# Start addresses in SBUF: wo at 128, the context at 352 and the MLP's inner layer at 224 behind a multiple of 2048

## The chip, the cores and the metric

The kernel runs on one core of a Trainium2 chip. The metric is device time in microseconds of one execution; the times below are the median of three runs and the time of the one execution that the profiler recorded.

## What is computed

64 sequences x of 64 tokens and 256 features attend to 64 sequences ctx, in three steps:

- a first block with small convolutions: both inputs are normalised per row, projected with 64 x 64 matrices (Wn, Wm, Wl), softmax(Mn^T Mm) weighs Ml, and Wo(...) + x follows;
- two layers of cross-attention with 16 heads of 128, kv_in being ctx:

```python
qh = (q_in @ wq + bq).reshape(b, q_len, H, K)
kh = (kv_in @ wk + bk).reshape(b, t, H, K)
vh = (kv_in @ wv + bv).reshape(b, t, H, K)
kh = jnp.concatenate([kh, jnp.broadcast_to(bias_k, (b, 1, H, K))], axis=1)
vh = jnp.concatenate([vh, jnp.broadcast_to(bias_v, (b, 1, H, K))], axis=1)
logits = jnp.einsum('bqhk,bthk->bhqt', qh, kh) / scale
weights = jax.nn.softmax(logits, axis=-1)
ctx = jnp.einsum('bhqt,bthk->bqhk', weights, vh).reshape(b, q_len, H * K)
return ctx @ wo + bo
```

  where q_in is the layer norm of x and the result is added to x;

- an MLP: x + gelu(layer_norm(x) @ w_fc1 + b_fc1) @ w_fc2 + b_fc2, with an inner layer of 1024.

All of it is fp32 to the outside. The large products are made of three fp32r matmuls each: every operand is split into a high part (rounded to fp32r) and a low part (the rest), and the kernel adds high x high, high x low and low x high.

## The kernel before

The 4096 tokens are cut into 8 blocks of 512. The first stage (the small block) works through 32 pairs of sequences. Then come 2 layers x 8 blocks, each block in 8 slots: four groups of four heads, two slots a group. The slot with the number U runs, on TensorE and in this order, `logits(U)` (line 1174, operands k_sb and q_sb), `values(U - 1)` (line 1189, v_sb and pt_sb), six projections of the coming group (line 1077, the helper `three`: two chunks of features x three products, 36 matmuls of 512 columns) and `output(U - 1)` (line 1205): for two pairs of sequences and four heads the three products of the context with wo, 24 matmuls of 256 columns. Behind the last slot of a block `finish` (line 1215) adds the bias rows. The MLP follows with `m_fc1` (line 1077 again) and `m_fc2` (line 1248), 96 matmuls of 256 columns a block. The order is written out by hand for each engine, with semaphores between them.

Of `output`, cx_hi and cx_lo are the stationary operands, 128 x 128, loaded afresh for each matmul, and w_hi_o and w_lo_o the moving ones:

```python
for n, (a, b) in enumerate(((hi, w_hi["o"]), (hi, w_lo["o"]), (lo, w_hi["o"]))):
    ins = e.matmul(ps_o[ph][:, D * i:D * i + D], a[:, i, P * hh:P * hh + P], b[:, hg, D * hh:D * hh + D],
```

In `m_fc2` the stationary operands are g_hi and g_lo, and the moving ones w2 lie in the groups 2 and 3 of w_hi_q and w_lo_q. In the projections the stationary operand is the weight (queries, keys, first MLP layer) or the context input c (values), the moving one h, c or the value weights.

ScalarE writes cx_hi out of PSUM (line 694), VectorE cx_lo (line 912), ScalarE q, k and v (lines 622, 626, 630). The transposed probabilities reach pt_sb by eight DMAs a slot from s_sb on SyncE's queue. GpSimd splits weights and writes k's bias column.

Where a tile lies is decided by `Space.put`: it hands out addresses one behind the other, at multiples of 2048 bytes per partition for tiles whose size is one, at multiples of 64 for others. The space begins at 16512; w_hi_q is at 18432, w_hi_o at 116736, w_lo_o at 133120, q_sb at 149504, k_sb at 161792, v_sb at 172032, s_sb at 180224, cx_hi at 184320, cx_lo at 188416, h and c from 192512, pt_sb at 217088, the small tiles behind it up to 227792. The tiles of the first stage (names in z_) lie over q_sb to cx_lo, those of the MLP (g_, last_, b2_bc) over the weights of k and v.

Of the kernel before, what the change touches and what calls it, by code (L numbers as in the profile page):

```python
# [15 lines left out]
F32 = mybir.dt.float32  # L16
F32R = mybir.dt.float32r
# [4 lines left out]
P = 128  # L22
BATCH, Q, D = 64, 64, 256
H, K, F = 16, 128, 1024
LAYERS = 2
TOK = 512
BLOCKS = BATCH * Q // TOK
PAIRS = TOK // P
DC = D // P
HG = 4  # L30
GROUPS = H // HG
KEYS = Q + 1
FT = F // P
EPS = 1e-5
SCALE = float(K) ** -0.5
ZPAIRS = BATCH // 2
ZX, ZS, ZL = 8, 6, 4
ZAHEAD = 8
ALL = LAYERS * BLOCKS

PRM = 5 * H + 2 * DC
# [11 lines left out]
def place(idx):  # L53
    return PLACE[idx // HG % GROUPS][idx % HG]
# [80 lines left out]
def build(nc, x, ctx, ctx_t, zw, zb, weights, rows, bo, b2, out):  # L135
    base = (nc.sbuf_base + 63) // 64 * 64
    sp = Space(nc, base)

    w_hi, w_lo, w_raw, w_at = {}, {}, {}, {}
    PIECE = DC * HG * K  # L140
    for n in "qkvo":
        w_hi[n], w_at[n] = sp.put("w_hi_" + n, [P, GROUPS, PIECE], F32R)
        w_lo[n], lo_at = sp.put("w_lo_" + n, [P, GROUPS, PIECE], F32R)
        w_raw[n], _ = sp.put("w_raw_" + n, [P, GROUPS, PIECE], F32, lo_at)
    q_sb, shared_at = sp.put("q_sb", [P, 6, TOK])
    k_sb, _ = sp.put("k_sb", [P, HG, 2 * PAIRS, KEYS])
    v_sb, _ = sp.put("v_sb", [P, PAIRS, HG * K])
    s_sb, _ = sp.put("s_sb", [P, 2 * HG, KEYS])

    cx_hi, _ = sp.put("cx_hi", [P, 2, HG * P], F32R)  # L150
    cx_lo, _ = sp.put("cx_lo", [P, 2, HG * P], F32R)
    shared_end = sp.at
    h_hi, _ = sp.put("h_hi", [P, DC, TOK], F32R)
    h_lo, h_at = sp.put("h_lo", [P, DC, TOK], F32R)
    h_raw, _ = sp.put("h_raw", [P, DC, TOK], F32, h_at)
    c_hi, _ = sp.put("c_hi", [P, DC, TOK], F32R)
    c_lo, _ = sp.put("c_lo", [P, DC, TOK], F32R)
    x_st, x_at = sp.put("x_st", [P, PAIRS, D])
    x_t, _ = sp.put("x_t", [P, DC, TOK], F32, x_at)
    kv_st, kv_at = sp.put("kv_st", [P, PAIRS, D])  # L160
    ct_st, _ = sp.put("ct_st", [P, DC, TOK], F32, kv_at)

    pt_sb, _ = sp.put("pt_sb", [P, 2 * HG, Q])
    ident, _ = sp.put("ident", [P, P])
    rows_sb, _ = sp.put("rows_sb", [P, K])
    pbt_sb, _ = sp.put("pbt_sb", [P, TOK], F32R)
    bw_sb, _ = sp.put("bw_sb", [P, D], F32R)
    bw_f, _ = sp.put("bw_f", [H + 1, D])
    lmat, _ = sp.put("lmat", [P, H, H + 1])
    pb_sb, _ = sp.put("pb_sb", [P, PAIRS, H + 1])  # L170
    prm, _ = sp.put("prm", [P, 2, PRM])
    small, _ = sp.put("small", [P, 3, 2 * HG])
    mx, sm, rc = small[:, 0, :], small[:, 1, :], small[:, 2, :]
    st6, _ = sp.put("st6", [P, PAIRS, 6])
    mv, _ = sp.put("mv", [P, PAIRS, 2])
    rstd, _ = sp.put("rstd", [P, PAIRS])
    mhalf, _ = sp.put("mhalf", [P, PAIRS])
    assert sp.at <= nc.sbuf_usable_end, (sp.at, nc.sbuf_usable_end)

    def parameter(which, layer):  # L180
# [5 lines left out]
    zs = Space(nc, shared_at)  # L186

    z_wt, _ = zs.put("z_wt", [P, 4, P])
    z_xn, _ = zs.put("z_xn", [P, D])
    z_sn, _ = zs.put("z_sn", [P, D])  # L190
    z_mn, _ = zs.put("z_mn", [P, 2, D])
    z_mm, _ = zs.put("z_mm", [P, 2, D])
    z_s, z_s_at = zs.put("z_s", [P, ZS, D])
    z_w, _ = zs.put("z_w", [P, 4, P])
    z_x, _ = zs.put("z_x", [P, ZX, D])
    z_p, z_p_at = zs.put("z_p", [P, 2, 4, D])
    z_pt, _ = zs.put("z_pt", [P, 2, 2, D])
    z_v, _ = zs.put("z_v", [P, 2, 2, P])
    z_o, _ = zs.put("z_o", [P, 2, D], F32, w_at["o"] + 3 * PIECE * 4)
    assert min(z_s_at, z_p_at) >= shared_at + HG * TOK * 4  # L200
    z_b, _ = zs.put("z_b", [P, 4])
    z_c, _ = zs.put("z_c", [P, 1])
    z_st6, _ = zs.put("z_st6", [P, 2, 6])
    z_mv, _ = zs.put("z_mv", [P, 2, 2, 2])
    z_rs, _ = zs.put("z_rs", [P, 2, 2])
    z_nmx, _ = zs.put("z_nmx", [P, 2, 2])
    z_sum, _ = zs.put("z_sum", [P, 4])
    z_rc, _ = zs.put("z_rc", [P, 4])
    assert zs.at <= shared_end

    g_hi, _ = sp.put("g_hi", [P, FT, TOK], F32R, w_at["k"])
    g_lo, _ = sp.put("g_lo", [P, FT, TOK], F32R, w_at["k"] + 16384)
    g_raw, _ = sp.put("g_raw", [P, 4, TOK], F32, w_at["v"])
    b2_bc, _ = sp.put("b2_bc", [P, D], F32, w_at["v"] + 8192)

    last_hi, _ = sp.put("last_hi", [P, 2, HG * P], F32R, w_at["v"] + 16384)
    last_lo, _ = sp.put("last_lo", [P, 2, HG * P], F32R, w_at["v"] + 20480)

    def context(U):
        return (last_hi, last_lo) if U == LAST - 1 else (cx_hi, cx_lo)  # L220
# [58 lines left out]
    with nc.Block() as block:  # L279
# [3 lines left out]
        def _(e):  # L283

            def load_piece(n, group, stage):
                src = weights[4 * stage + "qkvo".index(n)].rearrange("p (g c) -> p g c", g=GROUPS)
                e.dma_start(w_raw[n][:, group, :], src[:, group, :]).then_inc(w_ld[n][group], 16)
# [7 lines left out]
            def z_load(i):  # L295
                e.dma_start(z_x[:, i % ZX, :], xp[i]).then_inc(z_ld[i % ZL], 16)
                e.dma_start(z_s[:, i % ZS, :], cp[i]).then_inc(z_ld[i % ZL], 16)
# [21 lines left out]
            def z_store(i):  # L319
                e.wait_ge(S.z_outd, i + 1)  # L320
                e.dma_start(sp_pairs[i], z_o[:, i % 2, :]).then_inc(z_so[i % 2], 16)
# [11 lines left out]
            for i in range(ZL, ZAHEAD):  # L333
# [3 lines left out]
                z_load(i)  # L337
            for i in range(ZPAIRS):
                if i == 10:
# [7 lines left out]
                z_store(i)  # L347
                if i + ZAHEAD < ZPAIRS:
                    e.wait_ge(S.z_mvd, i + ZAHEAD - ZL + 1)
# [7 lines left out]
            for k in range(2):  # L357
                e.wait_ge(z_so[k], 16 * ZPAIRS // 2)
            load_piece("o", 3, 0)
# [117 lines left out]
        def _(e):  # L477
# [28 lines left out]
            def bias_columns(n):  # L506

                ge(e, S.qk_done, 2 * n)
                layer, head = n // (BLOCKS * GROUPS), HG * (n % GROUPS)
                e.wait_ge(S.prm_ok, layer + 1)  # L510
                e.tensor_copy(k_sb[:, :, :, Q], parameter(2, layer)[:, head:head + HG].unsqueeze(2)
                              .to_broadcast([P, HG, 2 * PAIRS])).then_inc(S.bias_col, 1)
# [15 lines left out]
            def context_low(g):  # L528
                e.wait_ge(S.c_hi_ok, g + 1)
                e.tensor_tensor(c_lo[:], ct_st[:], c_hi[:].bitcast(F32), ALU.subtract).then_inc(S.c_ok, 1)  # L530

            for i in range(ZPAIRS):
                if i == 21:
# [4 lines left out]
                if i == 31:  # L538
                    context_low(0)
            e.wait_ge(S.z_outd, ZPAIRS)  # L540
            bias_columns(0)
# [27 lines left out]
        def _(e):  # L569
# [44 lines left out]
            def evac(use):  # L614
# [3 lines left out]
                if kind == "Q":  # L618
                    e.wait_ge(S.q_mm, idx + 1)
                    if idx == 0:  # L620
                        e.wait_ge(S.z_vmm, ZPAIRS)
                    e.activation(q_sb[:, place(idx), :], ps_pr[bank][:], ACT.Identity,  # L622
# [685 lines left out]
```

## Time and profile before

| | us |
|---|---|
| median of three runs | 2140.18 (2139.60 to 2142.26) |
| the profiled execution | 2138.78 |
| its span, from the first to the last instruction | 2137.0 |

| engine | busy us | share of the span | instructions |
|---|---|---|---|
| TensorE, matmuls | 2081.5 | 97% | 23371 |
| TensorE, weight loads | 1799.6 | 84% | 23371 |
| VectorE | 1006.2 | 47% | 1934 |
| ScalarE | 1048.9 | 49% | 1859 |
| GpSimd | 312.1 | 15% | 307 |

The time is measured around the span. Busy time is the union of an engine's instructions; matmuls are pipelined and their recorded durations overlap, so that the distance between the starts of two matmuls tells more than the duration of one. The chain that ended last is followed back from the last instruction, at each step to what released it. L1205 is line 1205 of the kernel. PE is TensorE, PEld its weight loads, DVE VectorE, ACT ScalarE, POOL GpSimd, SP SyncE.

### The profile page before, as it was taken

Reading aid. Unit: us, or ns where it says so; the run is one execution under the profiler, and the core shown is the slowest. Engines: PE = TensorE matmul, PEld = TensorE weight load, DVE = VectorE, ACT = ScalarE, POOL = GpSimd, SP = SyncE. Lnnn points to the kernel's source line nnn. Section 1 sums busy time; section 2 is a strip of 40 time slices with the busy share of each in tenths; the row PEclk is TensorE's granted clock in tenths of the full one; section 3 lists DMA queues with packets and bytes.
Section 4 is the critical chain, followed back from the end, with each engine's and each line's share of the span. In section 5 each row is a group of like instructions: output and inputs, shape, how many; then the busy total and the mean of one; then the engine's idle time right before and its main releaser. Section 6 shows DMA issues by size and latency. Waiting matters only on the chain.

```text
span 2137.0 us, 53985 instructions
## 1 busy us (share of the span) xinstructions
PE 2081.5 (97%) x23371; PEld 1799.6 (84%) x23371; DVE 1006.2 (47%) x1934; ACT 1048.9 (49%) x1859; POOL 312.1 (15%) x307
## 2 busy tenths in 40 slices
PE   7888999999999999999999999999999999999999
PEld 5666888888888888888888888888888888888888
DVE  6784444343434444434444444444443434355553
ACT  5776554444344444444544444444444444445554
POOL 6892310000000000001320000000000000011110
PEclk9999999999999999999999999999999999999999
DMA  5531122222222212223422222222222222233432
GB/s 163 161 82 59 31 49 51 51 51 51 51 51 47 52 44 51 50 50 109 128 70 51 50 50 51 50 50 51 50 50 51 51 51 51 55 77 102 119 99 69
DMA packets 447702, 140.28 MB, mean 66 GB/s; under 512 B 383052, under 2 KB 432618, under 8 KB 447466
## 3 DMA queue, kind: packets, MB, share of 16 engines
q1 hardware_dynamic: 447466, 136.83, 26.0%
q8 instruction: 185, 3.03, 0.6%
q14 instruction: 51, 0.42, 0.1%
HBM read 73.83 MB, written 29.36 MB: 48 GB/s over the span
## 4 chain that ended last, share of the span: by engine, by line
PE 91%; POOL 3%; ACT 2%; DVE 2%; issue 1%; SPq 0%; DMA 0%; ACTq 0%; POOLq 0%; DVEq 0%
PE ps_pr L1077 53%; PE ps_o L1205 17%; PE ps_c L1189 7%; PE ps_l L1174 6%; PE ps_o L1248 4%; ACT z_p L575 1%; PE ps_l L1036 1%; DVE g_lo L863 1%; PE ps_o L1069 1%; POOL z_xn L497 1%; DVE z_nmx L761 1%; POOL z_sn L498 1%; ACT z_pt L583 1%; PE ps_pr L1127 1%; POOL z_rs L493 0%
## 5 line engine op out<-in xcount | busy, mean ns | idle before, releaser
L918 DVE TENSOR_REDUCE small<-ps_l 128x8 f32<-128x520 f32 x128 | 89.5, 699 | 640.9 <-PE ps_l L1174 640.9
L694 ACT ACTIVATE cx_hi<-ps_c 128x512 fp32r<-128x512 f32 x254 | 150.9, 594 | 481.7 <-PE ps_c L1189 481.7
L1205 PE MATMUL ps_o<-w_hi_o,cx_hi 128*128 128x256 f32 x1016 | 288.9, 284 | 0.0
L1205 PE MATMUL ps_o<-w_lo_o,cx_hi 128*128 128x256 f32 x1016 | 287.4, 283 | 0.0
L1205 PE MATMUL ps_o<-w_hi_o,cx_lo 128*128 128x256 f32 x1016 | 287.1, 283 | 0.0
L626 ACT ACTIVATE k_sb<-ps_pr,prm 128x512 f32<-128x512 f32 x256 | 176.7, 690 | 174.2 <-PE ps_pr L1077 174.2
L1077 PE MATMUL ps_pr<-h_hi,w_hi_q 128*128 128x512 f32 x640 | 256.9, 401 | 3.3 <-ACT g_raw L645 2.2
L1077 PE MATMUL ps_pr<-h_lo,w_hi_q 128*128 128x512 f32 x640 | 249.9, 390 | 0.0
L1077 PE MATMUL ps_pr<-h_hi,w_lo_q 128*128 128x512 f32 x640 | 249.0, 389 | 0.0
L622 ACT ACTIVATE q_sb<-ps_pr,prm 128x512 f32<-128x512 f32 x256 | 176.7, 690 | 134.4 <-PE ps_pr L1077 134.4
L630 ACT ACTIVATE v_sb<-ps_pr 128x512 f32<-128x512 f32 x256 | 153.1, 598 | 142.7 <-PE ps_pr L1077 142.7
L1077 PE MATMUL ps_pr<-w_hi_v,c_hi 128*128 128x512 f32 x512 | 206.6, 404 | 0.0
L1205 PEld LDWEIGHTS ps_o<-w_hi_o,cx_hi 128*128 128x128 f32 x1016 | 194.5, 191 | 6.5 <-issue 2.1
L1077 PE MATMUL ps_pr<-w_lo_v,c_hi 128*128 128x512 f32 x512 | 200.0, 391 | 0.0
L1077 PE MATMUL ps_pr<-c_hi,w_hi_k 128*128 128x512 f32 x512 | 199.5, 390 | 0.0
L1077 PE MATMUL ps_pr<-c_hi,w_lo_k 128*128 128x512 f32 x512 | 199.2, 389 | 0.0
L1077 PE MATMUL ps_pr<-c_lo,w_hi_k 128*128 128x512 f32 x512 | 199.2, 389 | 0.0
L1077 PE MATMUL ps_pr<-w_hi_v,c_lo 128*128 128x512 f32 x512 | 199.2, 389 | 0.0
L1205 PEld LDWEIGHTS ps_o<-w_lo_o,cx_hi 128*128 128x128 f32 x1016 | 194.5, 191 | 4.0
L1205 PEld LDWEIGHTS ps_o<-w_hi_o,cx_lo 128*128 128x128 f32 x1016 | 194.4, 191 | 0.0
L912 DVE TENSOR_TENSOR cx_lo<-ps_c,cx_hi 128x512 fp32r<-128x512 f32 x254 | 158.7, 663 | 0.0
L1189 PE MATMUL ps_c<-pt_sb,v_sb 64*64 64x64 f32 x8192 | 148.7, 221 | 0.9 <-DMA pt_sb<-s_sb 0.9
(154 smaller groups left out, 3659.6 us busy)
## 6 DMA issues: line engine op xcount, KB each, us to landing
pt_sb<-s_sb SPq DMA_DIRECT2D x1024, 32.0 KB, 2.0
x_st<-x_scratch SPq DMA_DIRECT2D x41, 512.0 KB, 3.8
x_turned<-x_st SPq DMA_DIRECT2D x68, 128.0 KB, 3.0
x_t<-x_turned SPq DMA_DIRECT2D x17, 512.0 KB, 3.8
ct_st<-ctx_t SPq DMA_DIRECT2D x16, 512.0 KB, 4.0
x_scratch<-x_st SPq DMA_DIRECT2D x16, 512.0 KB, 3.0
w_raw_q<-weights SPq DMA_DIRECT2D x12, 512.0 KB, 5.2
z_x<-x SPq DMA_DIRECT2D x32, 128.0 KB, 2.2
```

Source lines behind the costliest of these rows:

```text
L497: e.tensor_scalar(z_xn[:], z_x[:, i % ZX, :], z_mv[:, par, 0, 0:1], z_rs[:, par, 0:1], ALU.subtract, ALU.mult).then_inc(S.z_norm_x, 1)
L622: e.activation(q_sb[:, place(idx), :], ps_pr[bank][:], ACT.Identity, bias=parameter(0, layer)[:, head:head + 1]).then_inc(S.q_ev, 1)
L626: e.activation(k_sb[:, idx % HG, :, 0:Q], ps_pr[bank][:].rearrange("p (a c) -> p a c", c=Q), ACT.Identity, bias=parameter(1, layer)[:, hea ...
L630: e.activation(v_sb[:, idx % PAIRS, :], ps_pr[bank][:], ACT.Copy).then_inc(S.v_ev, 1)
L694: e.activation(by_batch(context(U)[0], b), ps_c[b][:].rearrange("p (s q) -> p s q", q=Q), ACT.Copy).then_inc(S.cxhi_done, 1)
L912: e.tensor_tensor(lo, ps_c[b][:].rearrange("p (s q) -> p s q", q=Q), hi.bitcast(F32), ALU.subtract).then_inc(S.cxlo_done, 1)
L918: e.reduce_max(four(mx), logits, AX.X).then_inc(S.max_done, 1)
L1077: ins = e.matmul(dst, a, b, start=(n == 0), stop=(n == len(terms) - 1))
L1174: ins = e.matmul(ps_l[64 * b:64 * b + 64, i, KEYS * j:KEYS * j + KEYS], q_sb[:, place(HG * n + j), t:t + Q], k_sb[:, j, 2 * (p0 + i) + b, ...
L1189: ins = e.matmul(ps_c[b][64 * c:64 * c + 64, o:o + Q], v_sb[r, p0 + i, k:k + 64], pt_sb[r, HG * i + hh, :], start=True, stop=True, skip_gr ...
L1205: ins = e.matmul(ps_o[ph][:, D * i:D * i + D], a[:, i, P * hh:P * hh + P], b[:, hg, D * hh:D * hh + D], start=(hg == 0 and i == 0 and hh = ...
L1248: ins = e.matmul(ps_o[p // 2][:, D * (p % 2):D * (p % 2) + D], g[:, j, t], w, start=(j == 0 and n == 0), stop=(j == FT - 1 and n == 2))
```

## The change

Only addresses change. wo, high and low, begins 128 bytes behind a multiple of 2048 (116864 and 133248). ident, lmat and pb_sb fill the space behind it, the other small buffers go ahead of the weights. h, c, the staging tiles and pt_sb come next, then q_sb, v_sb, cx (its high part at 199008, its low part at 203104, both 352 behind a multiple of 2048), k_sb (at 207232, 384 behind a multiple), s_sb and the bias tiles. g_hi and g_lo move 224 bytes up from the multiples that they were at, g_raw and b2_bc 2048; the last slot's context, last_hi and last_lo, is at 352 as cx is. Of the first stage's tiles z_w moves into the fourth group of w_hi_v, and all others lie from q_sb's new address on. No instruction, semaphore or order of work is changed.

```diff
--- before.py
+++ after.py
@@ -34,6 +34,9 @@
 EPS = 1e-5
 SCALE = float(K) ** -0.5
 ZPAIRS = BATCH // 2
+
+
+W_OFF, OFF = 128, 224
 ZX, ZS, ZL = 8, 6, 4
 ZAHEAD = 8
 ALL = LAYERS * BLOCKS
@@ -136,20 +139,33 @@
     base = (nc.sbuf_base + 63) // 64 * 64
     sp = Space(nc, base)
 
+    rows_sb, _ = sp.put("rows_sb", [P, K])
+    prm, _ = sp.put("prm", [P, 2, PRM])
+    small, _ = sp.put("small", [P, 3, 2 * HG])
+    mx, sm, rc = small[:, 0, :], small[:, 1, :], small[:, 2, :]
+    st6, _ = sp.put("st6", [P, PAIRS, 6])
+    mv, _ = sp.put("mv", [P, PAIRS, 2])
+    rstd, _ = sp.put("rstd", [P, PAIRS])
+    mhalf, _ = sp.put("mhalf", [P, PAIRS])
+
     w_hi, w_lo, w_raw, w_at = {}, {}, {}, {}
     PIECE = DC * HG * K
+    WEIGHT = GROUPS * PIECE * 4
+    sp.at = (sp.at + 2047) // 2048 * 2048
     for n in "qkvo":
-        w_hi[n], w_at[n] = sp.put("w_hi_" + n, [P, GROUPS, PIECE], F32R)
-        w_lo[n], lo_at = sp.put("w_lo_" + n, [P, GROUPS, PIECE], F32R)
+        hi_at, lo_at = sp.at, sp.at + WEIGHT
+        if n == "o":
+            hi_at, lo_at = hi_at + W_OFF, lo_at + W_OFF
+        w_at[n] = hi_at
+        w_hi[n], _ = sp.put("w_hi_" + n, [P, GROUPS, PIECE], F32R, hi_at)
+        w_lo[n], _ = sp.put("w_lo_" + n, [P, GROUPS, PIECE], F32R, lo_at)
         w_raw[n], _ = sp.put("w_raw_" + n, [P, GROUPS, PIECE], F32, lo_at)
-    q_sb, shared_at = sp.put("q_sb", [P, 6, TOK])
-    k_sb, _ = sp.put("k_sb", [P, HG, 2 * PAIRS, KEYS])
-    v_sb, _ = sp.put("v_sb", [P, PAIRS, HG * K])
-    s_sb, _ = sp.put("s_sb", [P, 2 * HG, KEYS])
-
-    cx_hi, _ = sp.put("cx_hi", [P, 2, HG * P], F32R)
-    cx_lo, _ = sp.put("cx_lo", [P, 2, HG * P], F32R)
-    shared_end = sp.at
+        sp.at = lo_at + WEIGHT
+        if n == "o":
+            ident, _ = sp.put("ident", [P, P])
+            lmat, _ = sp.put("lmat", [P, H, H + 1])
+            pb_sb, _ = sp.put("pb_sb", [P, PAIRS, H + 1])
+            sp.at = (sp.at + 2047) // 2048 * 2048
     h_hi, _ = sp.put("h_hi", [P, DC, TOK], F32R)
     h_lo, h_at = sp.put("h_lo", [P, DC, TOK], F32R)
     h_raw, _ = sp.put("h_raw", [P, DC, TOK], F32, h_at)
@@ -161,20 +177,20 @@
     ct_st, _ = sp.put("ct_st", [P, DC, TOK], F32, kv_at)
 
     pt_sb, _ = sp.put("pt_sb", [P, 2 * HG, Q])
-    ident, _ = sp.put("ident", [P, P])
-    rows_sb, _ = sp.put("rows_sb", [P, K])
+    q_sb, shared_at = sp.put("q_sb", [P, 6, TOK])
+    v_sb, _ = sp.put("v_sb", [P, PAIRS, HG * K])
+
+    PART = 2 * HG * P * 4
+    cx_at = sp.at + W_OFF + OFF
+    cx_hi, _ = sp.put("cx_hi", [P, 2, HG * P], F32R, cx_at)
+    cx_lo, _ = sp.put("cx_lo", [P, 2, HG * P], F32R, cx_at + PART)
+    sp.at = cx_at + 2 * PART
+    k_sb, _ = sp.put("k_sb", [P, HG, 2 * PAIRS, KEYS])
+    s_sb, _ = sp.put("s_sb", [P, 2 * HG, KEYS])
     pbt_sb, _ = sp.put("pbt_sb", [P, TOK], F32R)
     bw_sb, _ = sp.put("bw_sb", [P, D], F32R)
     bw_f, _ = sp.put("bw_f", [H + 1, D])
-    lmat, _ = sp.put("lmat", [P, H, H + 1])
-    pb_sb, _ = sp.put("pb_sb", [P, PAIRS, H + 1])
-    prm, _ = sp.put("prm", [P, 2, PRM])
-    small, _ = sp.put("small", [P, 3, 2 * HG])
-    mx, sm, rc = small[:, 0, :], small[:, 1, :], small[:, 2, :]
-    st6, _ = sp.put("st6", [P, PAIRS, 6])
-    mv, _ = sp.put("mv", [P, PAIRS, 2])
-    rstd, _ = sp.put("rstd", [P, PAIRS])
-    mhalf, _ = sp.put("mhalf", [P, PAIRS])
+    shared_end = sp.at - 4096
     assert sp.at <= nc.sbuf_usable_end, (sp.at, nc.sbuf_usable_end)
 
     def parameter(which, layer):
@@ -191,7 +207,7 @@
     z_mn, _ = zs.put("z_mn", [P, 2, D])
     z_mm, _ = zs.put("z_mm", [P, 2, D])
     z_s, z_s_at = zs.put("z_s", [P, ZS, D])
-    z_w, _ = zs.put("z_w", [P, 4, P])
+    z_w, _ = zs.put("z_w", [P, 4, P], F32, w_at["v"] + 3 * PIECE * 4)
     z_x, _ = zs.put("z_x", [P, ZX, D])
     z_p, z_p_at = zs.put("z_p", [P, 2, 4, D])
     z_pt, _ = zs.put("z_pt", [P, 2, 2, D])
@@ -208,13 +224,13 @@
     z_rc, _ = zs.put("z_rc", [P, 4])
     assert zs.at <= shared_end
 
-    g_hi, _ = sp.put("g_hi", [P, FT, TOK], F32R, w_at["k"])
-    g_lo, _ = sp.put("g_lo", [P, FT, TOK], F32R, w_at["k"] + 16384)
-    g_raw, _ = sp.put("g_raw", [P, 4, TOK], F32, w_at["v"])
-    b2_bc, _ = sp.put("b2_bc", [P, D], F32, w_at["v"] + 8192)
-
-    last_hi, _ = sp.put("last_hi", [P, 2, HG * P], F32R, w_at["v"] + 16384)
-    last_lo, _ = sp.put("last_lo", [P, 2, HG * P], F32R, w_at["v"] + 20480)
+    g_hi, _ = sp.put("g_hi", [P, FT, TOK], F32R, w_at["k"] + OFF)
+    g_lo, _ = sp.put("g_lo", [P, FT, TOK], F32R, w_at["k"] + 16384 + OFF)
+    g_raw, _ = sp.put("g_raw", [P, 4, TOK], F32, w_at["v"] + 2048)
+    b2_bc, _ = sp.put("b2_bc", [P, D], F32, w_at["v"] + 10240)
+
+    last_hi, _ = sp.put("last_hi", [P, 2, HG * P], F32R, w_at["v"] + 16384 + W_OFF + OFF)
+    last_lo, _ = sp.put("last_lo", [P, 2, HG * P], F32R, w_at["v"] + 20480 + W_OFF + OFF)
 
     def context(U):
         return (last_hi, last_lo) if U == LAST - 1 else (cx_hi, cx_lo)
```

## Rows read from the trace of the kernel before

**Rows 1.** The page: busy time by engine; the chain that ended last.
```profile
PE 2081.5 (97%) x23371; PEld 1799.6 (84%) x23371; DVE 1006.2 (47%) x1934; ACT 1048.9 (49%) x1859; POOL 312.1 (15%) x307
...
PE 91%; POOL 3%; ACT 2%; DVE 2%; issue 1%; SPq 0%; DMA 0%; ACTq 0%; POOLq 0%; DVEq 0%
```

**Rows 2.** Stretches: us, busy us and count per engine, granted clock, DMA share, GB/s.
```profile
200.00:1958.00 1758.00, 1752.59 (x20177) 1521.65 (x20177) 773.92 (x1465) 819.56 (x1294) 143.19 (x142) 1.00 0.24 56
```

**Rows 3.** Waits of TensorE: us in total, times, longest us.
```profile
PE ps_o L1248 <- DVE g_lo L863: 6.6, 7, 1.6
```

**Rows 4.** The chain in order of time, one slot: start us, us, what, count.
```profile
1422.10 8.38 PE ps_pr L1077 x36
1430.48 2.87 PE ps_o L1205 x24
1433.35 1.08 PE ps_l L1174 x32
```

**Rows 5.** Timeline of TensorE, one burst: start us, us, line, tiles, count.
```profile
1416.53 0.28 PE L1205 MATMUL ps_o<-w_lo_o,cx_hi 128*128 128x256 f32 x1
...
1419.29 0.64 PE L1215 MATMUL ps_o<-bw_sb,pbt_sb 81*128 81x256 f32 x4
```

**Rows 6.** Timeline of TensorE in the MLP, line 1248.
```profile
2100.11 0.28 PE L1248 MATMUL ps_o<-w_hi_q,g_lo 128*128 128x256 f32 x1
...
2101.19 0.28 PE L1248 MATMUL ps_o<-w_hi_q,g_lo 128*128 128x256 f32 x1
```

**Rows 7.** Timeline of TensorE in a slot, line 1077 up to the burst.
```profile
1410.97 0.39 PE L1077 MATMUL ps_pr<-w_hi_v,c_hi 128*128 128x512 f32 x1
...
1416.41 0.28 PE L1205 MATMUL ps_o<-w_hi_o,cx_hi 128*128 128x256 f32 x1
```

**Rows 8.** Timeline of TensorE in the first stage, two passes each.
```profile
101.66 0.60 PE L1024 MATMUL ps_pr<-z_xn,z_wt 128*128 128x256 f32 x2
102.09 0.59 PE L1026 MATMUL ps_pr<-z_sn,z_wt 128*128 128x256 f32 x2
```

**Rows 9.** Timeline of TensorE at the head of another burst.
```profile
1002.31 0.28 PE L1205 MATMUL ps_o<-w_hi_o,cx_hi 128*128 128x256 f32 x1
1002.42 0.28 PE L1205 MATMUL ps_o<-w_lo_o,cx_hi 128*128 128x256 f32 x1
```

**Rows 10.** Weight loads by group: busy us, mean ns of one, idle before.
```profile
L1205 PEld LDWEIGHTS ps_o<-w_hi_o,cx_hi 128*128 128x128 f32 x1016 | 194.5, 191 | 6.5 <-issue 2.1
...
L1077 PEld LDWEIGHTS ps_pr<-h_lo,w_hi_q 128*128 128x128 f32 x640 | 120.2, 188 | 22.2
```

**Rows 11.** Matmuls by group: count, busy us, mean ns of one, idle before.
```profile
L1205 PE MATMUL ps_o<-w_hi_o,cx_hi 128*128 128x256 f32 x1016 | 288.9, 284 | 0.0
...
L1248 PE MATMUL ps_o<-w_hi_q,g_hi 128*128 128x256 f32 x256 | 73.0, 285 | 8.0 <-DVE g_lo L863 6.6 <-issue 1.4
...
L1205 PE MATMUL ps_o<-w_hi_o,last_lo 128*128 128x256 f32 x8 | 2.3, 283 | 0.0
```

**Rows 12.** The chain in order of time, in the MLP.
```profile
2025.81 2.14 DVE g_lo L863
...
2028.09 11.75 PE ps_o L1248 x96
2039.84 8.20 PE ps_pr L1077 x36
```

**Rows 13.** Line 1174: count, duration ns at least, median and most.
```profile
L1174 PE MATMUL ps_l<-k_sb,q_sb x4096: 220/222/271, 203.9 to 1934.8; 128*64 128x65 f32 x196
```

**Rows 14.** The page, groups of ScalarE: busy us, mean ns, idle before.
```profile
L626 ACT ACTIVATE k_sb<-ps_pr,prm 128x512 f32<-128x512 f32 x256 | 176.7, 690 | 174.2 <-PE ps_pr L1077 174.2
...
L622 ACT ACTIVATE q_sb<-ps_pr,prm 128x512 f32<-128x512 f32 x256 | 176.7, 690 | 134.4 <-PE ps_pr L1077 134.4
```

**Rows 15.** DMA issues: count, size of one, median us to landing.
```profile
w_raw_o<-weights SPq DMA_DIRECT2D x8, 512.0 KB, 5.1
```

**Rows 16.** Tile g_lo: count, duration ns at least, median and most.
```profile
L863 DVE TENSOR_TENSOR g_lo<-g_raw,g_hi x64: 669/693/2729, 1931.7 to 2123.2; 128x512 fp32r<-128x512 f32 x64
```

## The prediction

> **What bounds the kernel now.** I read the page from the top. The busy line says that TensorE works 97% of the span and no other engine more than half of it, and the chain that ended last runs 91% over TensorE [rows 1]. So the time is the length of TensorE's own stream. In the stretch from 200 to 1958 us, which holds both attention layers, TensorE is busy for 1752.6 of 1758 us at a granted clock of 1.00, the upper of its two levels, 2.4 GHz [rows 2]. There a nanosecond per matmul is a nanosecond of the time, and a wait of another engine is worth nothing unless TensorE stands behind it. TensorE's longest waits outside the first stage are 6.6 us in all, for the MLP's inner layer [rows 3].
>
> The chain in order of time shows what a slot is [rows 4]: 36 projection matmuls (line 1077), 24 of the output projection (line 1205), the logits, the values, one behind the other without a gap. Durations of single matmuls overlap, so I read **distances of starts**, the pitch, from the timeline:
> - output projection, 256 columns: from 1416.53 to 1419.29 us are 23 pitches, 0.120 us each [rows 5];
> - MLP's second matmul, 256 columns: from 2100.11 to 2101.19 us are nine, 0.120 us each [rows 6];
> - projections, 512 columns: from 1410.97 to 1416.41 us are 24, 0.227 us each [rows 7].
>
> 256 columns more cost 0.227 - 0.120 = 0.107 us. So a 256-column matmul has 0.107 us of streaming and 0.013 us of something that doesn't depend on its length. Is that something fixed? Two rows say that it needn't be. The first stage's plain fp32 matmuls of 256 columns are issued as two passes each at half the column rate, so that one pass fills the array as long as a 512-column fp32r matmul does; two passes take 102.09 - 101.66 = 0.43 us, 0.215 us each, a 128-column weight load with each as well [rows 8]. The extra is 0.002 us there and 0.013 us where SBUF is read at the full column rate. And at the head of one burst two output matmuls stand only 0.11 us apart (1002.31 and 1002.42), though the phases of their addresses are those of all others [rows 9]. The weight loads of line 1205 last 191 ns in the mean, those beside the 512-column stream 188 ns [rows 10]: something lengthens them where load and short matmul chase each other.
>
> **The change, part by part.** No instruction, wait, DMA or order changes; only start addresses do. I follow the allocator. Before, every operand of the fp32r matmuls starts at a multiple of 512 bytes in SBUF: weights, h, c, cx, g, pbt and bw. After, wo (the moving operand of line 1205) is at 128 modulo 2048 and cx (its stationary operand) at 352, so stationary minus moving is 224. The inner layer g (stationary in line 1248) is at 224, and its w2, in the q weights, stays at 0: 224 again. All projections keep phase 0 on both sides, and so do pbt and bw (line 1215).
>
> (1) Line 1205. It has 3 x 1016 + 24 = 3072 matmuls in 128 bursts of 24 [rows 11]. What a new phase does to the 0.120 us is shown by no row. Lower bound: streaming and the 0.002 us of the fp32 passes, 0.109 us, which saves 11 ns. Upper bound: as much again on top, 0.131 us, which costs 11 ns. I take an estimate of 0.113 us, the head of a burst: it is the only shorter pitch of this matmul that the rows show, 0.11 where starts are printed to 0.01, and between the two I lean to the steady value. Some 22 pitches of a burst are then 7 ns shorter, 0.154 us, and 128 bursts give **19.7 us**. All of it is on the path, as TensorE goes straight on from the burst to the logits [rows 4].
>
> (2) Line 1248. 3 x 256 = 768 matmuls [rows 11] in 8 bursts of 96; 95 pitches x 7 ns x 8 = **5.3 us**. The chain of the last stage passes through the burst and then through the next block's first layer [rows 12], so this counts whole. At the bounds it is 8.4 us either way.
>
> (3) What moves without a new relation in TensorE's full-rate stream: q, k, v, h, c, s, the tile pt_sb, ident, the small buffers. k now starts at 384 modulo 2048 instead of 0. Its rows are 260 bytes long, so its 32 slices start at as many phases already, and their 4096 matmul records last 220 ns at least and 222 in the median [rows 13]: nothing. ScalarE writes k, in rows of 260 bytes, in 690 ns and q, in rows of 2048, in 690 ns [rows 14]; so 224 and 352 on cx and g should cost ScalarE nothing, and its 49% [rows 1] would hide it. If that cover were gone, 10 ns on two evacuations a slot would be 2.6 us. The probabilities' DMA reads 128-byte pieces at steps of 260 bytes before and after. wo's eight loads land 128 bytes further on; each takes 5.1 us [rows 15] and is issued slots ahead of its use. z_w now lies in a part of wv that is loaded later; SP, GpSimd and VectorE have the same instructions in the same order. All of these: 0, with 1 us either way kept for the range.
>
> Sum: 19.7 + 5.3 = 25.0 us. The profiled execution took 2138.8 us (span 2137.0 and 1.8 around it); the median of the runs is 2140.2, 1.4 more. So 2138.8 - 25.0 = 2113.8 for a profiled execution and **2115.2** for the median. With the bounds of (1) and (2), 11 ns on 128 x 23 + 8 x 95 = 3704 pitches is 40.7 us: 2099.5 or 2180.9.
>
> The bound of 0.109 us has a counterpart in the notes. The Trainium skill, page "TensorE: Matmul & The Clock Gate", section "Back-to-back issue gap", puts the isolated gap of a warm matmul at columns / 2.4 GHz plus 2.5 ns, as an estimate 109 ns for 256 columns and 216 for 512. The fp32 pass agrees with it (215), the fp32r matmuls don't (120 and 227), and here the measurement decides; if the new phase brought the page's figure, the time would be some 2100 us.
>
> **The rivals.**
> *Nothing happens.* The extra 13 ns belong to the fp32r matmul, not to addresses. For it: they are the same for 512 columns and for 256, in lines 1205 and 1248, for loads of cx, g, h, c and weights; a collision could be expected to scatter. The slices of k show no difference between phases, though at half the column rate. And a 512-column matmul leaves the next load 0.107 us more time, so only what holds up the stream itself could show there. Against it: the fp32 pass with its 2 ns, and the head of the burst. Time: 2140.2, give or take 3.
> The Trainium skill, page "SBUF — State Buffer", section "Who interferes with whom", is on this side: TensorE has two independent SBUF read ports, one for the moving operand and one for weight loads, and never waits for another engine. By that rule addresses don't matter and the time stays at 2140. No two full-rate pairs of the kernel before differ in phase, so this trace doesn't test the rule.
>
> *Slower.* Two readers start together, the moving one at twice the load's pace. If they collide while they are in the same part of SBUF, equal phases collide at the start and then draw apart; with the stationary operand 224 bytes ahead the fast reader has to overtake the slow one in mid-load and may pay for longer. It decides as soon as overtaking costs more than the joint start. With 7 ns more instead of less it is 25 us more, 2165; at the bound 2181. For it speaks that loads are already longer beside the short stream (191 against 188 ns); no row has a pair of this shape.
>
> *Half of it.* The gain comes from the pair cx and wo alone (its 128 bytes matter): 2120.5; or from g alone: 2134.9. Both are faster all the same.
>
> *The gain is taken back.* A slot shrinks by 0.15 of 13.4 us; the next engine is ScalarE at half load, so none becomes the bound. In the last stage a VectorE subtraction takes 2.14 us [rows 12] instead of 0.69 in the median [rows 16], and TensorE waits for it; a shift of some hundred ns can lengthen or remove that in each of 7 blocks: 1 or 2 us in all.
>
> **How the numbers follow.** Faster, in full or by half: 0.46, with 2115 as its value and 2100 to 2135 as its own range. Nothing: 0.40. Slower: 0.14. "Same" is within 0.2%, 4.3 us, about what a measurement of this kernel can tell from no change. The range takes in the two large cases, from 2100, the lower bound, to 2147; what it leaves out is most of the slower case.
>
> **What would show it.** Right: the pitch of lines 1205 and 1248 falls from 0.120 to about 0.113 us, while line 1077 stays at 0.227 and line 1215, whose phases are unchanged, at 0.120; the chain's pieces of 24 shrink from 2.87 to about 2.72 us, those of 96 from 11.75 to 11.1; the weight loads of line 1205 go from 191 to 188 ns. Wrong: 0.120 us everywhere, or more at lines 1205 and 1248; or a change in logits, values or projections, where I expect none.

## The result and the profile after

Seven runs of each kernel on the same chip: 2141.49 us before (2139.60 to 2142.51), **2133.39 us** after (2132.67 to 2134.39), ratio 0.9964 [0.9954, 0.9975]. The change saves 8.1 us by the medians, 0.4%: a third of the 25 us that were forecast. Below, line numbers are those of the new kernel, 16 higher than before.

The page, busy time and chain (answers to [rows 1]):

```profile
PE 2078.0 (97%) x23371; PEld 1792.3 (84%) x23371; DVE 1006.5 (47%) x1934; ACT 1049.2 (49%) x1859; POOL 312.0 (15%) x307
...
PE 91%; POOL 3%; ACT 2%; DVE 2%; issue 1%; SPq 0%; DMA 0%; ACTq 0%; POOLq 0%; DVEq 0%
```

The bound is the same: TensorE's own stream, and 3.5 us less of it busy. The chain in order of time, one slot (answers to [rows 4]; start us, us, what, count):

```profile
803.53 8.41 PE ps_pr L1093 x36
811.94 2.80 PE ps_o L1221 x24
814.74 1.08 PE ps_l L1190 x32
```

The burst of 24 is 2.80 us instead of 2.87. But the projections ahead of it, whose operands kept their phase, take 8.41 instead of 8.38. The timeline shows both in starts of matmuls (answers to [rows 5] and [rows 7]):

```profile
803.80 0.40 PE L1093 MATMUL ps_pr<-w_lo_v,c_hi 128*128 128x512 f32 x1
...
806.11 0.39 PE L1093 MATMUL ps_pr<-w_hi_v,c_lo 128*128 128x512 f32 x1
...
811.55 0.39 PE L1093 MATMUL ps_pr<-h_hi,w_lo_q 128*128 128x512 f32 x1
811.78 0.28 PE L1221 MATMUL ps_o<-w_hi_o,cx_hi 128*128 128x256 f32 x1
811.89 0.28 PE L1221 MATMUL ps_o<-w_lo_o,cx_hi 128*128 128x256 f32 x1
...
814.46 0.28 PE L1221 MATMUL ps_o<-w_hi_o,cx_lo 128*128 128x256 f32 x1
```

A pitch is the distance between the starts of two matmuls, a burst the unbroken run of one group of them. From 803.80 to 806.11 us are ten pitches of 0.231 us, from there to 811.55 us 24 of 0.227: a projection run starts slow and settles. From 811.78 to 814.46 us are 23 pitches of 0.117 us. At full resolution, first start to last:

| | before | after | times 128 slots |
|---|---|---|---|
| 24 output matmuls, in 105 of 128 slots | 2.753 us | 2.686 us | -8.6 us |
| 36 projections | 8.064 us | 8.088 in 91 of 127 slots, 8.064 in most others | +2.3 us |

In the other 23 slots the first pitch of a burst is longer in both kernels, and these bursts shrink by about as much (in the mean of all 128, 2.768 and 2.702 us). Single pitches of the new burst go round 113, 116, 118 and 120 ns, where the old one had 114 and 119 at its head and 120 from there on; the new head is at 116 or 117. Logits (0.931 us) and values (0.943 us) didn't move. Weight loads of line 1221 fell to the length that they have beside 512 columns (answer to [rows 10]):

```profile
L1221 PEld LDWEIGHTS ps_o<-w_lo_o,cx_hi 128*128 128x128 f32 x1016 | 191.1, 188 | 4.2
```

The MLP in the chain (answers to [rows 12]), and TensorE's wait for it (answer to [rows 3]):

```profile
2021.88 2.19 DVE g_lo L879
2024.07 0.14 issue
2024.20 11.44 PE ps_o L1264 x96
2035.65 8.20 PE ps_pr L1093 x36
```

```profile
PE ps_o L1264 <- DVE g_lo L879: 7.3, 7, 1.6
```

The undisturbed bursts of 96 went from 11.467 to 11.163 us (five) or 11.271 us (two); together 1.9 us. The eighth burst, whose start is disturbed, took 12.993 and 12.998 us. The wait for g_lo grew from 6.6 to 7.3 us, so that the whole MLP is 1.5 us shorter.

The two profiled executions are only 4.9 us apart (2138.78 and 2133.89), and this is how they add up: the first stage of the new one took 1.2 us more (first logits at 205.17 instead of 203.94 us; the other profiles of the new layout have them anywhere from 203.78 to 206.72), the attention layers 4.7 us less, the MLP 1.5 us less. The attention layers would have saved some 6 us but for one place near their end. TensorE waits there for ScalarE's g_raw, 2.21 us before and 2.19 us after; behind that wait the stretches read (us, busy us and count per engine, granted clock, DMA share, GB/s), before and after:

```profile
1941.20:1945.60 4.40, 4.33 (x25) 3.71 (x26) 3.20 (x6) 4.27 (x9) 0.00 (x0) 1.00 0.22 37
```

```profile
1936.70:1941.00 4.30, 4.26 (x12) 3.35 (x13) 2.61 (x6) 3.16 (x5) 0.00 (x0) 0.60 0.23 38
1937.10:1940.30 3.20, 3.20 (x9) 2.50 (x8) 2.08 (x4) 2.25 (x5) 0.00 (x0) 0.50 0.24 41
```

In the execution after, the granted clock fell to 0.50, the lower level (1.2 GHz), for some three us behind the wait; the 0.60 is a mean with the upper level before and behind. The same 12 matmuls and the step behind them took 4.45 us (1936.74 to 1941.19) instead of 2.86 (1941.27 to 1944.13): 1.6 us. Without the 1.2 and the 1.6 the pair would differ by 7.7 us; the medians differ by 8.1.

### The profile page after: what moved, and what is told of

Read it like the earlier page. It is cut to its first block, busy times and chain, and to the rows that moved or that the text cites. A ratio compares the mean times of both kernels' runs of the same rounds, so it can differ in the third digit from the quotient of the medians.

```text
span 2132.1 us, 53985 instructions
## 1 busy us (share of the span) xinstructions
PE 2078.0 (97%) x23371; PEld 1792.3 (84%) x23371; DVE 1006.5 (47%) x1934; ACT 1049.2 (49%) x1859; POOL 312.0 (15%) x307
## 3 DMA queue, kind: packets, MB, share of 16 engines
q8 instruction: 185, 3.03, 0.6%
## 4 chain that ended last, share of the span: by engine, by line
PE 91%; POOL 3%; ACT 2%; DVE 2%; issue 1%; SPq 0%; DMA 0%; ACTq 0%; POOLq 0%; DVEq 0%
PE ps_pr L1093 53%; PE ps_o L1221 17%; PE ps_c L1205 7%; PE ps_l L1190 6%; PE ps_o L1264 4%; PE ps_l L1052 1%; ACT z_p L591 1%; PE ps_o L1085 1%; DVE g_lo L879 1%; POOL z_xn L513 1%; POOL z_sn L514 1%; PE ps_pr L1143 1%; DVE z_nmx L777 1%; ACT z_pt L599 1%; POOL z_rs L509 0%
```

## The experiments

Phase is short for a start address modulo some power of two: 2048 bytes in the kernels' layout, 256 where the runs below show that period. Two theories stood at the start. **A**: the pitch of a full-rate fp32r matmul depends on where its two operands start, relative to each other, in some period. **B**: only the start of the stationary operand, which is loaded as the weight, decides. Against both stands the rival that TensorE's operand addresses don't matter and the gain comes from what else moved. Twelve kernels tell them and their successors apart.

**e1: TensorE alone.** Bursts of 24 matmuls on one pair of tiles, one operand moved by 32 bytes from burst to burst. A setting is the columns, the stationary operand's start and the moving one's.

```diff
+    sweeps.append([(256, 32 * k, 0) for k in range(64)])
+    sweeps.append([(256, 0, 32 * k) for k in range(64)])
...
+    sweeps.append([(512, 32 * k, 0) for k in range(64)])
+    sweeps.append([(256, 32 * k, 32 * k) for k in range(16)])
```

> A bench of its own: it copies x to the output and computes nothing of the reference. Bursts of 24 fp32r matmuls, every one with a fresh load of its 128-column stationary operand, whose start address and that of the moving operand are swept in steps of 32 bytes (and 4): 256 columns with the stationary operand moved, 256 with the moving one moved, 512 with the stationary one moved, 256 with both moved alike. Theory A (the difference of the two phases decides, as the two readers of TensorE collide in SBUF): 120 ns a matmul at difference 0, about 117 at 224, the same curve whichever of the two is moved (mirrored), 120 for both moved alike. Theory B (the start of the weight load alone decides, modulo some small power of two): 120 at multiples of it and 117 off them, no effect of the moving operand's start, and 117 for both moved alike off the multiples. If the extra 13 ns were fixed, 120 everywhere. For 512 columns A and B both expect a change from 227 to about 223 at the same starts, unless the length matters.

Measured, from the timeline, one row a burst (start us, us): the distance of two starts over 24 is the pitch.

```profile
29.56 3.03 PE L51 MATMUL ps<-mv,st 128*128 128x256 f32 x24
32.43 3.00 PE L46 MATMUL ps<-mv,st 128*128 128x256 f32 x24
35.27 2.99 PE L51 MATMUL ps<-mv,st 128*128 128x256 f32 x24
38.10 2.98 PE L46 MATMUL ps<-mv,st 128*128 128x256 f32 x24
40.91 3.00 PE L51 MATMUL ps<-mv,st 128*128 128x256 f32 x24
43.76 3.04 PE L46 MATMUL ps<-mv,st 128*128 128x256 f32 x24
46.64 2.99 PE L51 MATMUL ps<-mv,st 128*128 128x256 f32 x24
49.46 3.00 PE L46 MATMUL ps<-mv,st 128*128 128x256 f32 x24
52.30 3.03 PE L51 MATMUL ps<-mv,st 128*128 128x256 f32 x24
...
228.50 2.89 PE L51 MATMUL ps<-mv,st 128*128 128x256 f32 x24
231.23 3.00 PE L46 MATMUL ps<-mv,st 128*128 128x256 f32 x24
...
483.29 5.64 PE L51 MATMUL ps<-mv,st 128*128 128x512 f32 x24
488.76 5.75 PE L46 MATMUL ps<-mv,st 128*128 128x512 f32 x24
494.35 5.76 PE L51 MATMUL ps<-mv,st 128*128 128x512 f32 x24
...
839.74 3.03 PE L51 MATMUL ps<-mv,st 128*128 128x256 f32 x24
842.61 3.03 PE L46 MATMUL ps<-mv,st 128*128 128x256 f32 x24
845.48 3.03 PE L51 MATMUL ps<-mv,st 128*128 128x256 f32 x24
```

At 29.56 us both operands start alike. The eight rows behind it move the stationary one by 32 to 256 bytes; the last has the first one's 3.03 us again, and the series goes on in that period. The row at 228.50 us has the moving operand at 192. The row at 483.29 us has 512 columns and equal phases, the next two 32 and 64 bytes. In the last three both moved together, and nothing changes. Steady pitches in ns, from the ninth start of a burst to the head of the next, over 16:

| moved by, bytes | 0 | 32 | 64 | 96 | 128 | 160 | 192 | 224 |
|---|---|---|---|---|---|---|---|---|
| stationary, 256 columns | 119.9 | 118.3 | 118.0 | 117.4 | 118.6 | 120.1 | 117.7 | 118.2 |
| moving, 256 columns | 120.0 | 117.8 | 117.8 | 119.9 | 118.8 | 117.3 | 113.3 | 118.3 |
| both | 119.9 | 119.9 | 119.9 | 119.9 | 119.9 | 119.9 | 119.9 | 119.9 |
| stationary, 512 columns | 227.2 | 233.2 | 233.4 | 233.9 | 233.4 | 233.4 | 229.0 | 232.8 |

A holds in the main: the pitch changes when one operand moves and stays when both move alike, with a period of 256 bytes. B falls: with the stationary operand at rest the pitch still changes, and moving it together with the other changes nothing. The rival falls too, since no other engine computes in this stream. Three things didn't fit A as I had it: the 224 of the change is worth 2 ns here and not 3, the two rows of 256 columns aren't mirror images, and 512 columns are best with equal phases, as the projections have them, instead of 4 ns shorter off them.

**e2: the new layout with every phase back at 0.** From here on `W_OFF, OFF` alone is edited, unless more is shown.

```diff
-W_OFF, OFF = 128, 224
+W_OFF, OFF = 0, 0
```

> The changed kernel with both offsets at 0: its order of tiles, but all fp32r operands at multiples of 512 again. Theory A and B: 120 ns at the output projection and the MLP's second matmul, the settling of the projections back at 8.064 us for 36 starts, time as before the change, 2141 us. Rival (the 24 ns more that most slots' projections take come from where k, q, v, h and c lie): 120 ns but 8.088 us in most slots, time 2144 us.

Measured: 2140.97 us, ratio 1.0001 [0.9991, 1.001]. The pieces of the chain are the old ones:

```profile
1409.84 8.38 PE ps_pr L1093 x36
1418.22 2.87 PE ps_o L1221 x24
```

What moved besides the two phases is worth nothing, within the 2 us of the interval, as the prediction's (3) said of it.

**e3: wo at 0, context and inner layer at 224.**

```diff
-W_OFF, OFF = 128, 224
+W_OFF, OFF = 0, 224
```

> The changed kernel with wo back at a multiple of 2048 and the context at 224: the difference is 224 as in the change. Theory A (difference) and B (start of the load): 116.7 ns in the output projection, time as with the change, 2133 us. Rival (wo's own 128 matters): 120 ns there, about 2140 us.

Measured: 2131.44 us, ratio 0.9954 [0.9937, 0.9971].

```profile
1405.53 8.39 PE ps_pr L1093 x36
1413.92 2.80 PE ps_o L1221 x24
```

Burst 2.685 us, projections 8.067. The burst needs the difference of 224 and not wo's own 128; and without the 128 the projections' loss is gone but for 3 ns.

**e4: wo and context both at 128.**

```diff
-W_OFF, OFF = 128, 224
+W_OFF, OFF = 128, 0
```

> The changed kernel with wo and the context both at 128 and the inner layer at 0: difference 0 everywhere. Theory A: 120 ns at both places, 2141 us. Theory B with a modulus over 128 bytes: 116.7 ns in the output projection, about 2134 us; with a modulus of 128 or less: as A.

Measured: 2148.68 us, ratio 1.0037 [1.0024, 1.005]: slower, by 8.1 us against the 2140.55 of the kernel before, measured beside it.

```profile
1413.71 8.43 PE ps_pr L1093 x36
1422.15 2.88 PE ps_o L1221 x24
1425.02 0.47 PE ps_o L1231 x4
...
1427.67 8.39 PE ps_pr L1093 x36
```

The burst is at 120 ns (2.757 us), as A has it for equal phases. The projections, which weren't touched, take 8.107 us in 109 of 127 slots, 37 ns more in the mean of all: 4.7 of the 8.1 us. Of the rest the profile shows 0.4 us in the bursts and 1.3 us in the first stage, which scatters by more than that from profile to profile; what is left stays open. The longer projections were in neither theory, and they are the loss of the change, only larger. The last row shows a slot without the loss. In the first slot of a block, behind the four matmuls of the bias rows (line 1231, equal phases), the projections take the 8.064 us of the kernel before, in e4 as in the change, in all 15 such slots. Two causes were left: k, which starts at 128 modulo 256 in both kernels, or an after-effect of the output burst itself.

**e6 and e7: k alone.** e6 takes e2 and puts k at 128 modulo 2048; e7 takes the change and puts k at a multiple of 256.

```diff
+    sp.at = (sp.at + 2047) // 2048 * 2048 + 128
     k_sb, _ = sp.put("k_sb", [P, HG, 2 * PAIRS, KEYS])
```
```diff
+    sp.at = (sp.at + 255) // 256 * 256
     k_sb, _ = sp.put("k_sb", [P, HG, 2 * PAIRS, KEYS])
```

> The changed kernel with both offsets at 0 and k 128 behind a multiple of 2048, where it came to lie by 128 modulo 256 in the change. If k's start makes the projections settle longer: 8.088 us for 36 starts in most slots and 2143 to 2144 us. If it is the output projection's phase that does: 8.064 us, 2141 us.

> The change as it is, but k at a multiple of 256. If k's start makes the projections settle longer: 8.064 us, and some 2.5 to 3 us less than the change, 2130.5 us. If not: 8.088 us and the change's 2133 us.

Measured: 2141.26 us for e6 (ratio 0.9997 [0.9988, 1.0006]; bursts 2.753 and 8.064 us), 2133.49 us for e7 (0.9967 [0.9952, 0.9981]; 2.686 and 8.088). Each is what it was without the edit: k's start has no part in it. One of e6's ten executions, the profiled one, took only 2134.98 us. Its attention layers are as long as before; its MLP is 4.0 us shorter, and TensorE waited for g_lo 3.3 us in four blocks, not 6.6 in seven. So single executions of one kernel can differ by most of the change's gain, and the medians are what counts.

**e5: TensorE's slot with nothing around it.** The same four groups of matmuls a slot, no waits in the stream, 38 settings of (wo, context, k) modulo 256, four slots each.

```diff
+CONFIGS = [(w, (w + d) % 256, 0) for w in (0, 64, 128, 192) for d in range(0, 256, 32)] + [(0, 0, 128), (128, 96, 128), (0, 224, 128), (128, 128, 128), (192, 0, 128), (0, 0, 0)]
```

> A bench without waits: it computes nothing of the reference and only runs TensorE's stream of a slot (logits, values, 36 projection matmuls, 24 output matmuls) over fixed data, four slots for each of 38 settings of the start of wo, of the context minus wo, and of k, modulo 256. The first and last settings are those of the kernel before. If the gain at the output projection and the loss in the projections behind it are both TensorE's own, with no other engine in it, the bench shows 2.753 us for 24 output starts and 8.064 for 36 projection starts at differences of 0 with wo at 0, and 2.685 and 8.088 us at wo 128 and difference 224. If the loss needs the rest of the kernel (waits, other engines' accesses), it shows 8.064 everywhere.

Measured, the chain in order of time; the setting (128, 128, 128) begins at 1913.39 us, behind (0, 224, 128):

```profile
1910.60 2.80 PE ps_o L98 x24
...
1915.57 8.39 PE ps_pr L78 x36
1923.96 2.87 PE ps_o L98 x24
...
1929.01 8.43 PE ps_pr L78 x36
```

| wo, context modulo 256 | slot us | burst us | projections us | the kernel with it |
|---|---|---|---|---|
| 0, 0 | 13.427 | 2.752 | 8.064 | before, e2: 2.753, 8.064 |
| 128, 96 (the change) | 13.387 | 2.686 | 8.088 | 2.686, 8.088 |
| 0, 224 | 13.366 | 2.685 | 8.067 | e3: 2.685, 8.067 |
| 128, 128 | 13.446 to 13.480 | 2.757 | 8.073 to 8.107 | e4: 2.757, 8.107 |
| 192, 0 | 13.387 | 2.708 | 8.067 | e8: 2.709, 8.067 |

The stream without waits gives the kernel's figures to about a nanosecond, so gain and loss both arise in TensorE's own stream. And the rows show where the loss comes from: at 1915.57 us the first projections of the new setting still take the 8.39 us of the old one, since the output burst ahead of them was the old one's; only behind the first new burst are they 8.43. How fast a projection run settles is **inherited from what ran before it**, the output burst above all, across 96 small matmuls of logits and values. That burst isn't the whole of it: with 128, 128 and k at 0, four slots in a row took 8.065, 8.073, 8.107 and 8.074 us for the projections.

**e8: wo at 192, context at 256**, the difference 64 that gave 113.3 ns in e1 with the moving operand at 192.

```diff
-W_OFF, OFF = 128, 224
+W_OFF, OFF = 192, 64
```

> The changed kernel with wo at 192 and the context 64 further on, at 256; the inner layer at 64. The bench of phases had 113.3 ns for one of the two ways to make a difference of 64 (the moving operand at 192) and 118.0 for the other. If that steady pitch carries over: 113.3 ns in the output projection, 20 us less there, 2115 to 2122 us. If a burst of 24 behind other work settles into the slower rhythm: 118 ns, 2135 us or more.

Measured: 2131.14 us, ratio 0.9955 [0.994, 0.997].

```profile
1406.80 8.40 PE ps_pr L1093 x36
1415.21 2.83 PE ps_o L1221 x24
```

Neither expected time came: the bursts of 24 stayed at 117.7 ns (2.709 us), not 113.3, but even so the kernel is 9.9 us faster than the one before. The MLP's bursts with the same difference took 10.85 us in some blocks (113.3 ns) and 11.26 in others (117.7): one pair of addresses has more than one steady rhythm. TensorE alone shows it too, in another series of e1 that moves the stationary operand by 4 bytes:

```profile
437.90 2.89 PE L51 MATMUL ps<-mv,st 128*128 128x256 f32 x24
```

This burst has the stationary operand at 64, as the one at 35.27 us has. Behind a burst at 60 it settles at 113.3 ns; behind one at 32 it had 118.0. The 24 matmuls are the same, so what came before picks the rhythm.

**e9: 4-byte steps**, each burst behind twelve matmuls with equal phases.

```diff
-REP = 24
+REP = 30
...
+    sweeps.append([(256, 4 * k, 0) for k in range(64)])
+    sweeps.append([(256, 0, 4 * k) for k in range(64)])
+    sweeps.append([(512, 4 * k, 0) for k in range(64)])
```

> A bench of its own, nothing of the reference is computed. Before each setting 12 matmuls at difference 0 bring TensorE into the same rhythm; then 30 fp32r matmuls, the difference of the two starts in steps of 4 bytes over 256: 256 columns with the stationary operand moved, 256 with the moving one moved, 512 columns with the stationary one moved. If the difference alone decides and the scatter of the first sweep came from what ran before, the two 256-column sweeps are mirror images, with 116.7 ns at 224. If the rhythm that a burst falls into also depends on where it starts, they are not. At 512 columns: 226.7 ns at difference 0 is the least, if the kernel's projections have nothing to gain from offsets; any value under 226 would be worth an offset for h and c (1 ns is 5 us).

Measured, pitch of the last twelve of each burst: for 256 columns 113.3 to 123.3 ns, without order in 4-byte steps (stationary at 0: 120.0, at 76: 113.3, at 88: 116.7, at 204: 123.3). The difference isn't all: the stationary operand at 64 gives 117.8, the moving one at 192, the same difference, 113.3. For 512 columns, where the stationary operand alone was moved, no start is below 226.7, which equal phases and nine others have, and 28 of 64 are at 233.3: the projections' steady pitch has nothing to gain from a phase.

**e10: e5's slot in finer steps of the context.**

```diff
+CONFIGS = [(0, d, 0) for d in (8, 16, 24, 32, 40, 48, 56, 72, 80, 88, 96, 104, 176, 184, 192, 200, 204, 208, 212, 216, 220, 224, 228, 232, 236, 240, 244, 248, 252)] + [(w, (w + 224) % 256, 0) for w in (32, 96, 160, 224)] + [(w, (w + 216) % 256, 0) for w in (0, 64, 128, 192)]
```

> The slot bench again, with wo at 0 and the context at finer steps, and with wo elsewhere at differences of 224 and 216. The change's slot took 13.387 us there, that of wo at 0 and 224 13.367, that of the kernel before 13.427. If the difference decides smoothly, the best lies within 16 bytes of 224 and takes 13.35 to 13.37 us, and no setting beats 13.34; if fine steps matter by themselves, some setting lies well under.

Measured, wo at 0: context at 24: 13.473 us a slot; 88: **13.300**; 204: 13.507; 220: 13.467; 224: 13.367; 228: 13.434. Before it was 13.427. Four bytes beside 224 its gain is gone, and both slots are longer than before. At 88 the chain has

```profile
519.68 8.38 PE ps_pr L78 x36
528.06 2.74 PE ps_o L98 x24
```

2.627 us from first start to last, and 3 ns more than before in the projections: 0.127 us less than the slot of before, 16.3 us over 128.

**e12: the change without the inner layer's 224.**

```diff
-    g_hi, _ = sp.put("g_hi", [P, FT, TOK], F32R, w_at["k"] + OFF)
-    g_lo, _ = sp.put("g_lo", [P, FT, TOK], F32R, w_at["k"] + 16384 + OFF)
+    g_hi, _ = sp.put("g_hi", [P, FT, TOK], F32R, w_at["k"])
+    g_lo, _ = sp.put("g_lo", [P, FT, TOK], F32R, w_at["k"] + 16384)
```

> The change without the MLP's part: g_hi and g_lo back at multiples of 2048. If the inner layer's 224 gives 3.3 ns on 760 pitches, this is 2.4 us slower than the change, 2136 us, with 11.46 us for 96 starts of the MLP's second matmul instead of 11.16; if it gives nothing on the path, 2133.4 us.

Measured: 2135.49 us, ratio 0.9972 [0.996, 0.9983], 2.1 us above the change's median; the MLP's bursts are the old ones:

```profile
2000.36 11.75 PE ps_o L1264 x96
```

The two intervals overlap, so the 2.1 us are a size and not a proof; the bursts' 11.469 against 11.163 us are the proof.

**e11b: the best setting of e10 in the kernel.** wo at 0, context and inner layer at 88. Tiles start at multiples of 32 (e11, which asked for tiles at 88, gave no kernel and no time), so each is allotted 24 bytes longer and used from there on. All is computed as before.

```diff
+W_OFF, OFF, REST = 0, 64, 24
...
+    def shifted(name, middle, last, at):
+        t, _ = sp.put(name, [P, REST // 4 + middle * last], F32R, at)
+        return t[:, REST // 4:].rearrange("p (a b) -> p a b", a=middle)
...
+    cx_hi = shifted("cx_hi", 2, HG * P, cx_at)
```

> The changed kernel with wo at a multiple of 2048 and the context and the inner layer 88 bytes behind one (views into slightly larger tiles, as tiles start at multiples of 32). The slot bench had 2.627 us for 24 output starts there, 8.067 for 36 projection starts and 13.300 us a slot, 0.127 less than the kernel before. If the bench holds for the kernel: 128 x 0.127 = 16 us less, and some 3 to 4 us more in the MLP's second matmul: 2120 to 2123 us. If other engines' accesses wash a fine setting out: 2130 to 2135 us.

Measured: **2124.00 us** (2122.65 to 2124.94), ratio 0.9922 [0.9909, 0.9936]: 16.4 us faster than the 2140.44 beside it, twice the change's gain, and the fastest kernel here. It is 1 us above the 2120 to 2123 expected.

```profile
1412.07 0.48 PE ps_o L1235 x4
...
1414.72 8.43 PE ps_pr L1097 x36
1423.15 2.74 PE ps_o L1225 x24
...
1428.07 8.38 PE ps_pr L1097 x36
```

The burst is 2.627 us in 105 of 128 slots, as in e10. The projections are at 8.067 in 93 of 127 slots. 15 slots, one of them in these rows, have e4's 8.108: they are the first slots of the blocks, behind the four matmuls of the bias rows (line 1235), the very slots that had 8.064 in e4. Twelve more are at 8.080 or 8.127. Of the MLP's bursts four are 10.865 to 10.879 us, three 11.16.

## Why the prediction was right and wrong

**Right.** The reading of the bound: TensorE's stream sets the time, a nanosecond per matmul of the attention layers came out as one of the time, no other engine took over. The mechanism in kind: the pitch depends on where the two operands start relative to each other (e1). The direction. The weight loads of the output projection fell from 191 to 188 ns, as announced. Lines 1093 (once settled) and 1231 kept their 0.227 and, in the mean, 0.120 us. The new layout by itself is worth nothing (e2), k's start nothing (e6, e7).

**Wrong, step (1): the size.** 7 ns per matmul of the output projection were forecast, 19.7 us. It was 67 ns for 23 pitches, **2.9 ns**, 8.6 us. The estimate took the first pitch of a burst (0.11 us, [rows 9]) as a steady value that collisions lengthen. That pitch, 114 ns at full resolution, belongs to the start-up of a burst: the kernel before has 119 and 120 right behind it, and the new one begins at 116 or 117 and goes below only later. That a 113.3 ns rhythm exists was right (e1, e9, and e11b's bursts settle into it); that 224 bytes would reach it was not in any row. The direction of 224 wasn't either. It was luck with good odds: of e10's 29 contexts with wo at 0, 21 make the slot shorter than before, and six, 220 and 204 among them, longer.

**Wrong, step (2), in the same term.** 5.3 us forecast; the bursts gave 1.9 us, the whole MLP 1.5 (profile) or 2.1 (e12).

**Wrong, a term put at nothing: the projections.** The prediction had them keep phase 0 on both sides and so their time, and its step (3) had 0 for all the rest. They lost 2.3 us though none of their operands changed phase. The prediction named this itself as what would show it wrong. The mistake was to treat every group of matmuls as independent of the one before. e4 has the effect alone: equal phases, an output burst as long as before, and 8.1 us slower, 4.7 of them in the projections. e5 shows how it is handed on.

The sum with measured terms: -8.6 (output) + 2.3 (projections) - 1.5 (MLP) = -7.8 us; measured -8.1, from -5.4 to -9.9 by the interval. The 1.6 us at the lower clock are not in the sum; with them it is -6.2, which the interval holds too.

**The rivals.** *Nothing happens* falls. The Trainium skill, page "SBUF — State Buffer", section "Who interferes with whom", has TensorE read moving data and weights through two independent ports. In e1, with no other engine computing, the pitch goes from 119.9 to 113.3 ns by moving one start and stays at 119.9 when both move; here the measurement decides: the two reads of a full-rate fp32r stream aren't independent in time. *Slower* was right in kind for other distances (123.3 ns at 204 in e9; 13.507 us a slot in e10) and for 512 columns, not for 224. *Half of it*: both parts gave, in about the proportion of their matmuls; but wo's 128 isn't needed (e3). *The gain is taken back*: the wait for g_lo took 0.7 us, the projections' loss, which was no rival, 2.3.

The lower bound of 0.109 us was reached as a steady pitch nowhere: the least of e9's 128 settings is 113.3 ns, and of its 64 with 512 columns 226.7. The Trainium skill, page "TensorE: Matmul & The Clock Gate", section "Back-to-back issue gap", puts the isolated gap of a warm matmul at columns / 2.4 GHz plus 2.5 ns, as an estimate 109 and 216 ns; no steady pitch of an fp32r matmul here came down to it. That the range had 2133.39 in it is luck: it lies between the two cases that the range was made of, and neither of them happened.

**What stays open.** Why: no run looks inside SBUF. The period of 256 bytes, equal phases at 120.0 ns whatever they are, and a memory that outlasts two groups of small matmuls are measured; banks, arbitration or buffering behind it are not. Nor is it settled why the bias rows give the slow start in e11b and the fast one in e4, or what share of the 8.1 us the clock took: each profile shows one execution. It fell to 0.50 behind the g_raw wait in the profiles of the change, e3, e7 and e11b, and stayed at 1.00 there in those of before, e2, e4, e6, e8 and e12.

## What to carry to other kernels

Where TensorE is the bound and reloads weights for each 256-column fp32r matmul, the start addresses of both operands modulo 256 bytes are a tuning parameter; here it was worth up to 6% of those matmuls (120.0 against 113.3 ns); sweep them in steps of a few bytes, as there is no slope to follow. Sweep in the true sequence of matmul groups, without the waits: such a stream gave the kernel's burst lengths to a nanosecond, and it shows what a burst does to the groups behind it. Don't take the shortest distance at the head of a burst for what the steady stream can reach.

## What the runs showed of the hardware that wasn't expected

- A 256-column fp32r matmul with its own weight load has steady pitches from 113.3 to 123.3 ns, by the start addresses of its operands, each time behind the same twelve matmuls (e9).
- 512 columns: 226.7 ns with equal phases, around 233.3 with most of e1's others and 28 of e9's 64: the longer matmul doesn't hide it.
- One pair of addresses can hold two steady rhythms, 113.3 and 117.7 ns (e8; e1 with the stationary operand at 64), and what ran before sets how the next 512-column run begins: 8.064, 8.088 or 8.107 us for the same 36 matmuls (before, change, e4).
- Behind TensorE's wait of 2.2 us for g_raw the granted clock fell to 0.50 in four of ten profiles and stayed at 1.00 in six with the same wait; the same 12 matmuls took 4.45 and 2.86 us.
